# Spreading the ternary quantisation steps of a fused Perceiver kernel over more tiles of its attention loop

## The chip, the cores and the metric

The kernel runs on the 8 cores of one Trainium2 chip. Each core computes 64 of the 128 latent rows of one of four batch items. The cores exchange nothing. The time is device microseconds (us) of the slowest core; lower is better. Engines: TensorE (PE, its weight loads PEld), VectorE (DVE), ScalarE (ACT), GpSimd (POOL), SyncE (SP, which issues most transfers).

## The reference, cut to what matters

Six residual blocks follow each other. `x` is (4, 128, 128), the context (4, 2048, 128).

```
x = x + L0_xattn(ctx, layernorm(x))   # 16 heads of 64, 2048 masked context keys + 128 latent keys
x = x + L0_attn(layernorm(x))         # causal, squared softplus
x = x + L0_ffn(layernorm(x))          # 8 experts, top 2, and a shared one
x = x + L1_xattn(layernorm(x), ctx)   # one head over the raw context
x = x + L1_attn(layernorm(x))         # 16 heads, position bias
x = x + L1_ffn(layernorm(x))          # ternary expert weights
```

The last block quantises its weights (8 experts and a shared one, W1 and W2) to three values per row before it uses them:

```
scale = clip(mean(abs(W), -1), 1e-5, None)
w_q   = clip(round(W / scale), -1, 1) * scale
```

These weights depend on no activation. They are needed only at the very end of the kernel.

## The kernel before

**The long loop.** The first block takes more than half of the time. It runs over 68 tiles: 4 passes (one for 4 heads each) of 17 key tiles (`KT`), the latent tile first, then the 16 context tiles. `place(n)` gives pass and key tile of tile n; below, the position of a tile in its pass is (n - 1) mod 17, from 0 to 16. A tile is:

- TensorE: `scores(n + 3)`, three matmuls of 512 columns into `ps_s` (high and low parts of split float32 numbers); then `values(n)`, three more into `ps_o`, from `probl` and `probh`.
- ScalarE: `expo`, the exponential from `ps_s` to `prob` (L977), and `high`, the rounded high part `probh` (L983).
- VectorE or GpSimd: `low`, the rest `probl` = `prob` - `probh` (L391). `low_engine(n)` says which: VectorE for even tiles up to 51 and for the last three (66 to 68), GpSimd for the others. So in passes 1 to 3 they alternate, and in pass 4 GpSimd makes tiles 52 to 65. This is as it was after the change, too.

`prob`, `probh` and `probl` have three buffers. `values(n)` waits for `low(n)`.

**The next pass's maxima.** While pass k runs, the row maxima of the scores of pass k + 1 are found: steps ("Q", "max", "lat", "mT") and the output steps "y" of the pass before, put at positions by `mx_slots`. TensorE writes each into one of three banks `mx`, VectorE reads it (L1228 for a maximum), and the bank is free again. In the second and third pass the two Q steps are at position 1, the y steps at 2 and 3, the 16 maxima and "lat" (L1232, L1235: the negated maximum `nm`) at 4 to 10, "mT" (TensorE turns `nm`, L591; VectorE adds it to a row, L1240) at 11, and the two row steps (L414, L1207, into one row of `Qh` and `Ql`) at 12 and 13. `scores` of the next pass's first two tiles wait for them (`m_rows`). The fourth pass has only its y steps, at positions 2 and 3.

**Order on VectorE.** Each engine runs its instructions strictly in the order of its program. In iteration n VectorE's program has: `low(n + 2)`, if it is VectorE's; the steps of `mx_slots`; a row step; and last what `SETUP_SLOTS[n - 1]` holds:

```
for step in beside(n - 1):
    setup(*step)
```

**The ternary steps.** `TERNARY` has 22 of them, all on VectorE: 2 "scale" (a reduction of 128x2304, L1147, and two or three small instructions, L1149, L1150, L1153), 9 "steps" (three instructions L1159: two of 128x128, one of 128x256), 2 "clip" (one instruction of 128x2304, L1168) and 9 "scaled" (three instructions L1161, as in "steps"). They work in place in `w1q` and `w2q`, which SP's transfers fill at the start. The next reader is TensorE, in the part behind the loop, which waits for `c_tern` of 9. `QUIET` keeps these steps out of the queues of the other engines. They issue no transfer.

**Behind the loop.** The sums go through L992 (ScalarE) and two y steps into `xs`, and the other five blocks follow, a chain of small steps, with warming matmuls (`keep_warm`) in its waits.

Of the kernel before, what the change touches and what calls it, by code (L numbers as in the profile page):

```python
# [31 lines left out]
KT = CT + 1  # L32
H, DH = 16, 64
NQ = 4
# [16 lines left out]

TERNARY = [("scale", 0), ("scale", 1)] + [("steps", i) for i in range(9)] + [("clip", 0), ("clip", 1)] + [("scaled", i) for i in range(9)]

WVO_ORDER = [0, 2, 4, 6, 1, 3, 5, 7]
MAX_FILLS = 3
GAP_FILLS = 2
SETUP_SLOTS = ([[("wvo", i)] for i in WVO_ORDER[MAX_FILLS + GAP_FILLS:]] + [[] for _ in range(MAX_FILLS + GAP_FILLS)] + [[("rel", 0)]]
               + [[] for _ in range((NQ - 1) * KT - 9)]
               + [TERNARY[len(TERNARY) * i // (KT - 4):len(TERNARY) * (i + 1) // (KT - 4)] for i in range(KT - 4)])
SETUP_STEPS = sum(SETUP_SLOTS, [])  # L60
QUIET = {"rel", "scale", "steps", "clip", "scaled"}
QUERY_FILLS = [("wq", i) for i in range(2)]
# [5 lines left out]
         + [(w, i) for i in range(1, 5) for w in ("w1T", "w2T")])  # L68
SETUP_FILLS = QUERY_FILLS + KEY_FILLS + VALUE_FILLS + [("wvo", i) for i in WVO_ORDER[:MAX_FILLS + GAP_FILLS]] + [s for s in SETUP_STEPS if s[0] not in QUIET] + TURNS
assert len(SETUP_SLOTS) <= TILES  # L70


def setup_fill(name, i):

    return SETUP_FILLS.index((name, i)) + 1
# [6 lines left out]
def pass_steps(k):  # L82
    keys = [("key", 0, HELD)] if k == 0 else []
    return ([("Q", k, i) for i in range(2)] + keys + [("max", k, i) for i in range(4 * QH)]
            + [("lat", k, 0), ("mT", k, 0)])
# [25 lines left out]
def halves(steps):  # L111
# [4 lines left out]
BESIDE_MAXIMA = {("max", 0, i): step for i, step in  # L116
                 zip((0, 2, 5, 7, 10, 12, 15), VALUE_FILLS + [("wvo", i) for i in WVO_ORDER[:MAX_FILLS]])}
GAP_STEPS = pass_steps(1)[:GAP]


def fetching():

    steps = list(GAP_STEPS)
    for i in range(GAP_FILLS):
        steps.insert(2 * i + 2, ("wvo", WVO_ORDER[MAX_FILLS + i]))
    return steps
# [34 lines left out]
def build(nc, A, out):  # L161
    with ExitStack() as ctx:
# [211 lines left out]
        def tl_wait_done(eng, fill):  # L374

            eng.wait_ge(tl_free, fill)
# [79 lines left out]
        def _(pe):  # L456
# [3 lines left out]
            def setup(name, i):  # L460
# [20 lines left out]
                elif name == "wvo":  # L481
                    if i == WVO_ORDER[0]:
                        tl_wait_done(pe, setup_fill("wv", 3))
# [1156 lines left out]
```

## Time and profile before

| | |
|---|---|
| median of 3 runs | 266.04 us (265.74 to 267.03) |
| span of the profiled execution, slowest core (core 0) | 264.4 us |
| spans of the eight cores | 260.8 to 264.4 us |
| busy share of the span: PE, DVE, ACT, POOL | 89%, 67%, 54%, 28% |
| tiles 1 to 68, by TensorE's `values` (core 0) | some 49 to 182 us |
| pass 2, pass 3 | some 79 to 112, 112 to 145 us |
| pass 4 | some 145 to 182 us |

The span is the time from the first to the last instruction in one execution of core 0; the median of the runs lies 1.6 us over it. Matmul rows overlap: the time between the starts of two of them is what a matmul costs. The time of an instruction on VectorE also overlaps the next one's by up to 0.08 us, so that two maxima that took 0.69 us each start 0.61 us apart.

### The profile page before, as it was taken

Reading aid. Unit: us, or ns where it says so; the run is one execution under the profiler, and the core shown is the slowest. Engines: PE = TensorE matmul, PEld = TensorE weight load, DVE = VectorE, ACT = ScalarE, POOL = GpSimd, SP = SyncE. Lnnn points to the kernel's source line nnn. Section 1 sums busy time; section 2 is a strip of 40 time slices with the busy share of each in tenths; the row PEclk is TensorE's granted clock in tenths of the full one; section 3 lists DMA queues with packets and bytes.
Section 4 is the critical chain, followed back from the end, with each engine's and each line's share of the span. In section 5 each row is a group of like instructions: output and inputs, shape, how many; then the busy total and the mean of one; then the engine's idle time right before and its main releaser. Section 6 shows DMA issues by size and latency. Waiting matters only on the chain.

```text
span 264.4 us, 3985 instructions; the slowest of 8 cores (260.8 to 264.4 us)
## 1 busy us (share of the span) xinstructions
PE 236.1 (89%) x1368; PEld 171.3 (65%) x1377; DVE 177.8 (67%) x488; ACT 143.1 (54%) x263; POOL 74.1 (28%) x82
## 2 busy tenths in 40 slices
PE   7398987999999999999999999728989999888994
PEld 2177666678777887678877888516546837454484
DVE  4096987258772798826988999993444853695554
ACT  2348638767779766687667979601281133242120
POOL 4031450313744133233234879200000000000200
PEclk9779999799999999999999999956999999999999
DMA  6999530000000000002700000003000000000000
GB/s 91 275 204 266 204 123 36 4 0 0 0 0 2 2 2 0 1 0 84 255 0 0 4 0 1 0 0 89 2 0 2 4 0 0 0 2 0 0 2 5
DMA packets 6819, 11.00 MB, mean 42 GB/s; under 512 B 752, under 2 KB 4496, under 8 KB 6544
## 3 DMA queue, kind: packets, MB, share of 16 engines
q1 hardware_dynamic: 6368, 10.11, 13.7%
q10 hardware_dynamic: 432, 0.64, 0.9%
q8 instruction: 11, 0.18, 0.3%
q14 instruction: 8, 0.07, 0.1%
HBM read 10.72 MB, written 0.03 MB: 41 GB/s over the span
## 4 chain that ended last, share of the span: by engine, by line
PE 61%; DVE 24%; ACT 6%; DMA 4%; issue 2%; POOL 1%; ACTq 0%; DVEq 0%
PE mx L458 20%; PE ps_o L458 18%; PE ps_s L458 15%; PE setup L458 6%; DMA arena<-in_Wq 4%; DVE w1q L1159 3%; DVE w2q L1159 2%; DVE tern L1147 2%; DVE probl L391 2%; DVE w1q L1161 1%; DVE Ql L1207 1%; ACT prob L977 1%; ACT probh L983 1%; DVE Qh L414 1%; DVE arena L1464 1%
## 5 line engine op out<-in xcount | busy, mean ns | idle before, releaser
L391 POOL TENSOR_TENSOR probl<-prob,probh 128x512 fp32r<-128x512 f32 x40 | 54.1, 1355 | 73.0 <-ACT probh L983 72.5
L983 ACT CAST probh<-prob 128x512 fp32r<-128x512 f32 x68 | 42.2, 620 | 17.3 <-PE ps_o L458 15.7
L977 ACT ACTIVATE prob<-ps_s,maskb 128x512 f32<-128x512 f32 x68 | 46.8, 689 | 8.7 <-PE ps_s L458 7.9
L1228 DVE CUSTOM_DVE_ANT_0 junk<-mx,maskrow 128x512 bf16<-128x512 f32 x64 | 41.4, 687 | 5.2 <-PE mx L458 5.0
L458 PE MATMUL ps_o<-warm 128*128 128x512 bf16 x115 | 32.4, 399 | 1.9 <-POOL warm L1549 1.5
L458 PE MATMUL ps_o<-probl,xh 128*128 128x512 f32 x64 | 27.3, 427 | 6.9 <-DVE probl L391 6.9
L391 DVE TENSOR_TENSOR probl<-prob,probh 128x512 fp32r<-128x512 f32 x28 | 20.2, 725 | 19.3 <-ACT probh L983 19.2
L458 PE MATMUL ps_s<-Ql,xTh 128*128 128x512 f32 x68 | 28.1, 414 | 2.6 <-ACT prob L977 1.6
L458 PE MATMUL mx<-xTh,Qh 128*128 128x512 f32 (+1 forms) x80 | 26.9, 386 | 1.3 <-DVE Ql L1221 0.9
L458 PE MATMUL ps_s<-Qh,xTl 128*128 128x512 f32 x68 | 27.2, 400 | 0.0
L458 PE MATMUL ps_s<-Qh,xTh 128*128 128x512 f32 x68 | 27.0, 398 | 0.0
L1579 POOL TENSOR_TENSOR lrs<-lve,half 64x1 f32<-64x1 f32 (+1 forms) x7 | 3.8, 546 | 80.2 <-DVE lve L1306 80.2
L458 PE MATMUL ps_o<-probh,xl 128*128 128x512 f32 x64 | 26.0, 406 | 0.0
L458 PE MATMUL ps_o<-probh,xh 128*128 128x512 f32 x64 | 25.9, 404 | 0.0
L458 PEld LDWEIGHTS ps_o<-probl,xh 128*128 128x128 f32 x64 | 12.4, 193 | 11.3 <-DVE probl L391 8.3
L458 PEld LDWEIGHTS ps_o<-warm 128*128 128x128 bf16 x124 | 11.2, 101 | 12.3 <-issue 3.8
L458 PEld LDWEIGHTS mx<-xTh,Qh 128*128 128x128 f32 x80 | 14.2, 188 | 6.0 <-DVE Ql L1221 1.2
L458 PEld LDWEIGHTS ps_s<-Ql,xTh 128*128 128x128 f32 x68 | 12.8, 188 | 7.7 <-ACT prob L977 2.8
L458 PEld LDWEIGHTS ps_s<-Qh,xTh 128*128 128x128 f32 x68 | 12.9, 190 | 3.1
L458 PEld LDWEIGHTS ps_s<-Qh,xTl 128*128 128x128 f32 x68 | 12.9, 189 | 2.4
L458 PEld LDWEIGHTS ps_o<-probh,xh 128*128 128x128 f32 x64 | 12.5, 195 | 2.9
L458 PEld LDWEIGHTS ps_o<-probh,xl 128*128 128x128 f32 x64 | 12.5, 195 | 2.3
(298 smaller groups left out, 386.9 us busy)
## 6 DMA issues: line engine op xcount, KB each, us to landing
w2q<-in_w SPq DMA_DIRECT2D x1, 1152.0 KB, 13.2
arena<-in_Wkv SPq DMA_DIRECT2D x2, 512.0 KB, 11.2
xf<-in_ctx SPq DMA_DIRECT2D x2, 512.0 KB, 11.9
xf<-in_ctxT SPq DMA_DIRECT2D x1, 1024.0 KB, 4.8
wkT<-in_ctx SPq DMA_DIRECT2D x1, 1024.0 KB, 6.4
wsq<-in_squares SPq DMA_DIRECT2D x1, 648.0 KB, 9.6
prob<-in_swiglu_out SPq DMA_DIRECT2D x1, 576.0 KB, 4.2
arena<-in_Wq ACTq DMA_DIRECT2D x1, 512.0 KB, 10.3
```

The source lines that it names most:

```text
L391: eng.tensor_tensor(probl[:, n % 3, :], prob[:, n % 3, :], probh[:, n % 3, :].bitcast(F32), ALU.subtract).then_inc(s_pl[low_engine(n)], 1)
L414: return (eng.copy if k == 0 else eng.tensor_copy)(Qh[0:1, k % 2, :, v, :], low_row[:, v, :, :]).then_inc(m_high, 1)
L458: return pe.matmul(o, l, r, start=start, stop=stop)
L977: act.activation(prob[:, n % 3, :], ps_s[n % 2][:, :], ACT.Exp, bias=maskb[:, i:i + 1]).then_inc(s_exp, 1)
L983: act.copy(probh[:, n % 3, :], prob[:, n % 3, :]).then_inc(s_ph, 1)
L1147: link(dve.tensor_reduce(s2[:, 0, :], w[:, :].rearrange("p (t d) -> p t d", d=width), AX.X, ALU.add, apply_absolute_value=True))
L1159: ins = dve.tensor_scalar(a, a, s2[:, 1, j:j + 1], MAGIC, ALU.mult, ALU.add)
L1161: ins = dve.tensor_scalar(a, a, -MAGIC, s2[:, 2 if s2 is tern[1] else 0, j:j + 1], ALU.add, ALU.mult)
L1207: dve.tensor_tensor(Ql[0:1, k % 2, :, v, :], low_row[:, v, :, :], Qh[0:1, k % 2, :, v, :].bitcast(F32), ALU.subtract).then_inc(m_rows, 1)
L1228: mx_done(dve.tensor_tensor_reduce(junk[:, MX_NUMBER[step] % MXB, :], mx[:, :], maskrow[:, 512 * c:512 * c + 512], 1.0, -3.0e38, ALU.add, ...
L1464: ins = dve.scalar_tensor_tensor(a, a, rc[:, c:c + 1], relB[:, 4 * g + n4, :], ALU.mult, ALU.add)
L1579: pool.tensor_tensor(lrs[0:rows, :], lve[0:rows, :], half[0:rows, 0:1], ALU.pow).then_inc(ln_rstd, 1)
```

## The change

The ternary steps move from the slots of tiles 52 to 64 to those of tiles 13 to 63 (the first step falls at tile 15). No instruction is added or removed. No other engine's program changes.

```diff
+SPREAD = (NQ - 1) * KT
 ...
-               + [[] for _ in range((NQ - 1) * KT - 9)]
-               + [TERNARY[len(TERNARY) * i // (KT - 4):len(TERNARY) * (i + 1) // (KT - 4)] for i in range(KT - 4)])
+               + [[] for _ in range(3)]
+               + [TERNARY[len(TERNARY) * i // SPREAD:len(TERNARY) * (i + 1) // SPREAD] for i in range(SPREAD)])
```

Worked out, one step a tile (position in its pass in brackets):

```
scale 0, 1      tiles 15 (14), 17 (16)
steps 0 to 8    tiles 19 (1), 22 (4), 24 (6), 26 (8), 29 (11), 31 (13), 33 (15), 36 (1), 38 (3)
clip 0, 1       tiles 40 (5), 43 (8)
scaled 0 to 8   tiles 45 (10), 47 (12), 50 (15), 52 (0), 54 (2), 57 (5), 59 (7), 61 (9), 63 (11)
```

Before, one or two steps stood at each of tiles 52 to 64: scale 0 at 52, both clips at 59, scaled 7 and 8 at 64.

## Rows read from the trace of the kernel before

**Rows 1.** The page's slices (40 of 6.6 us): busy tenths, TensorE's granted clock in tenths.

```profile
PE   7398987999999999999999999728989999888994
...
DVE  4096987258772798826988999993444853695554
...
PEclk9779999799999999999999999956999999999999
```

**Rows 2.** Timeline of TensorE, end of pass 4: start, duration, instruction, [idle before <- releaser].

```profile
169.79 0.39 PE L458 MATMUL ps_o<-probh,xh 128*128 128x512 f32 x1
176.84 0.79 PE L458 MATMUL ps_o<-probl,xh 128*128 128x512 f32 x1 [6.66 <-DVE probl L391]
...
181.05 0.63 PE L458 MATMUL ps_o<-probh,xh 128*128 128x512 f32 x1
```

**Rows 3.** Timeline of VectorE, pass 4.

```profile
144.69 2.53 DVE L1147 TENSOR_REDUCE tern<-w1q 128x18 f32<-128x2304 f32 x1
...
168.72 1.36 DVE L1168 TENSOR_SCALAR w1q<-w1q 128x2304 f32<-128x2304 f32 x1
...
171.51 0.48 DVE L1161 TENSOR_SCALAR w1q<-w1q,tern 128x128 f32<-128x128 f32 x2
...
172.17 0.48 DVE L1161 TENSOR_SCALAR w1q<-w1q,tern 128x128 f32<-128x128 f32 x2
...
176.09 0.69 DVE L391 TENSOR_TENSOR probl<-prob,probh 128x512 fp32r<-128x512 f32 x1
```

**Rows 4.** Timeline of GpSimd and of ScalarE, pass 4.

```profile
156.11 11.11 POOL L391 TENSOR_TENSOR probl<-prob,probh 128x512 fp32r<-128x512 f32 x8 [1.00 <-ACT probh L983]
...
170.27 0.62 ACT L983 CAST probh<-prob 128x512 fp32r<-128x512 f32 x1
```

**Rows 5.** Instructions on the tile `tern`: durations in ns, least/median/most, first and last start.

```profile
L1159 DVE TENSOR_SCALAR w1q<-w1q,tern x18: 273/275/1378, 151.8 to 168.1; 128x128 f32<-128x128 f32 x18
L1161 DVE TENSOR_SCALAR w1q<-w1q,tern x18: 281/282/285, 171.5 to 177.5; 128x128 f32<-128x128 f32 x18
L1159 DVE TENSOR_SCALAR w2q<-w2q,tern x9: 340/344/1398, 153.3 to 168.3; 128x256 f32<-128x256 f32 x9
...
L1147 DVE TENSOR_REDUCE tern<-w2q x1: 2555/2555/2555, 147.8 to 147.8; 128x9 f32<-128x2304 f32 x1
```

**Rows 6.** Stretches: length, then busy us (and instructions) of each engine, clock, DMA.

```profile
91.90:105.40 13.50, 13.25 (x61) 10.47 (x60) 12.82 (x38) 8.77 (x15) 4.53 (x4) 1.00 0.01 1
124.80:138.60 13.80, 13.56 (x61) 10.73 (x59) 12.85 (x38) 9.08 (x15) 4.94 (x4) 1.00 0.43 147
...
176.00:178.00 2.00, 1.16 (x3) 0.83 (x3) 2.00 (x8) 0.00 (x0) 0.00 (x0) 0.50 0.00 0
```

**Rows 7.** Timelines of VectorE, GpSimd and TensorE among the maxima of pass 2.

```profile
93.14 0.69 DVE L1228 CUSTOM_DVE_ANT_0 junk<-mx,maskrow 128x512 bf16<-128x512 f32 x1
93.75 0.69 DVE L1228 CUSTOM_DVE_ANT_0 junk<-mx,maskrow 128x512 bf16<-128x512 f32 x1
...
93.15 1.29 POOL L391 TENSOR_TENSOR probl<-prob,probh 128x512 fp32r<-128x512 f32 x1 [2.86 <-ACT probh L983]
...
94.98 0.63 PE L458 MATMUL mx<-xTh,Qh 128*128 128x512 f32 x2
```

**Rows 8.** Timelines of VectorE and TensorE at the end of pass 1.

```profile
77.98 0.68 DVE L1207 TENSOR_TENSOR Ql<-low_row,Qh 1x512 fp32r<-1x512 f32 x1
...
79.36 1.01 DVE L391 TENSOR_TENSOR probl<-prob,probh 128x512 fp32r<-128x512 f32 x1 [0.69 <-ACT probh L983]
...
82.36 0.40 PE L458 MATMUL mx<-probl,xh 128*128 128x512 f32 x1
```

**Rows 9.** Timeline of TensorE: its waits for the row chain, ends of passes 2 and 3.

```profile
105.36 1.03 PE L458 MATMUL mx<-con,nm 128*1 128x128 f32 x8 [0.25 <-DVE nm L1235]
...
112.07 0.47 PE L458 MATMUL ps_s<-Ql,xTh 128*128 128x512 f32 x1 [0.52 <-DVE Ql L1207]
...
144.90 0.47 PE L458 MATMUL ps_s<-Ql,xTh 128*128 128x512 f32 x1 [0.19 <-DVE Ql L1207]
```

## The prediction

> **What bounds the kernel now.** I read the page's slices first, then the list of waits, then the timelines of each engine around what these two showed. The slices [rows 1] show TensorE at nine tenths nearly throughout the loop, so the loop is TensorE's, but for one slice of seven and one of two tenths at the end of pass 4; VectorE is full there, and in the same slices the granted clock falls to 5 and 6 tenths. The list of waits puts the hole down to `probl` on VectorE. The timeline places it: TensorE ends a matmul at 170.18 us and starts the next at 176.84 after 6.66 us of waiting for VectorE's low part [rows 2]. That is `low(66)`, the first of the three low parts that VectorE makes in pass 4. Its input was not late: ScalarE had finished even the last high part, of tile 68, at 170.89 [rows 4]. VectorE was late, because its program has `low(66)` behind seven of the nine "scaled" steps. It started on the ternary work at 144.69 and was busy with it (and with two y steps between) up to `low(66)` at 176.09 [rows 3]. So some 31 us of VectorE's program were put into a pass that takes TensorE some 26 us. All eight cores have this wait, with 6.65 or 6.66 us.
>
> **What is removed.** After the change only scaled 3 to 8 stand in pass 4, six groups of three instructions; VectorE has nothing else there until `low(66)` than two y steps, so it waits for ScalarE and not the other way round. TensorE's cadence in pass 4 is 0.233 us a matmul (169.55 to 169.79 and so on). Nine matmuls are left at 170.18; the first would start at 170.02, the seventh needs `low(68)`, which can start at 170.92 and takes 0.61, so 171.55; the last then ends at some 172.5. Before it ended at 181.68 [rows 2]. **Gain 9.2 us**: the 6.92 of waits (6.66 and one of 0.26), and the rest because the nine matmuls ran at a granted clock of 0.50, the level of 1.2 GHz [rows 6], where they cost 0.43 us each and not 0.233. The clock came back at 184 us. The two y steps and the first matmuls behind the loop ran slow too; I take 0.5 us for them (the eight y matmuls spread over 1.77 us where eight took 1.05 in the loop give 0.7; a part is behind other waits). Bounds 0 and 1. In pass 4 nothing new comes up close behind: GpSimd makes eight low parts in 11.11 us, 1.39 each [rows 4], against 1.40 for six matmuls, as before.
>
> **What is added to passes 1 to 3, by steps.** Uncontended prices: a reduction 2.5 us and some 0.6 for its small instructions; a group of "steps" or "scaled" 0.65 (groups start at 171.51 and 172.17, 0.66 apart [rows 3]); a clip 1.36. A second price comes from the neighbour. The same three instructions take at least 273 ns and 340 ns, but up to 1378 and 1398 ns while GpSimd works; those of L1161, all after GpSimd's last low part, never more than 285 [rows 5]. The long ones end just after one of GpSimd's instructions ends. So a group that meets one of GpSimd's low parts under way waits for its end, up to 1.3 us, once a group, as GpSimd has only one low part in some 3.9 us in these passes [rows 7]. The reductions did not wait. (The Trainium skill, SBUF — State Buffer, section "Who interferes with whom", has it so: a `tensor_scalar` in a two-port mode and a GpSimd instruction hold one port pair for their whole length and the later one blocks, while a `tensor_reduce` never does. The trace agrees, 1378 against 273 ns. Without that rule the sum would be 3 us lower, 259.2; with it, it is the one below.)
>
> Where does VectorE have room? Among the maxima, positions 4 to 10, it is busy 12.82 of 13.50 us in pass 2 and 12.85 of 13.80 in pass 3 [rows 6]: idle 0.68 and 0.95. TensorE is full there as well, at 13.25 and 13.56, and cannot catch up. Three banks let VectorE be late by some 0.85 us: the second matmul of the pair at 94.98 goes into the bank of the maximum read from 93.75 to 94.36 [rows 7]. What exceeds the room reaches TensorE at "mT", which waits for `nm` already [rows 9], so being late at `nm` is being late for good. I followed each step in the timeline.
>
> - Tiles 15 and 17, the scales: VectorE is free at 78.59 [rows 8], the first takes until 81.65, and `low(18)` comes then instead of at 79.36, done at 82.3 to 82.65 where TensorE wants it at 82.36. **0.3**. The second ends at some 86.0, and `low(20)` at 86.7 against 87.27, where TensorE wants it. Steps 0 at tile 19 goes into a gap.
> - Pass 2, tiles 22, 24, 26: the first arrives at 93.75 and meets GpSimd's low part (93.15 to 94.44 [rows 7]), 1.2; the others as I place them just after GpSimd, 0.65 each. 2.5 less the 0.7 idle, **1.7** (1.6 followed in steps). Steps 4 at tile 29 delays the row chain by 0.3, but the row step then ends with GpSimd's low part as it does now. Steps 5 and 6 have room.
> - Pass 3, tiles 38, 40, 43: steps 8 meets GpSimd, 1.4, clips 1.5 and 1.4; 4.3 less 0.95, **3.35**. Scaled 0 at tile 45 stands behind `nm` and ahead of the row sum that waits for TensorE for 0.5 us: **0.1**. Scaled 1 at tile 47 meets GpSimd's low part and pushes the second row step, on which TensorE waits at 144.90 [rows 9]: **0.5**.
>
> Together 5.9 us. Queued behind each moved step are the low part of the next even tile and the next maximum; the low parts have 2 us and more to spare except where named, the maxima 0.85. Behind scaled 2 there is nothing. SP's transfers stand behind the same semaphores as before; only the last comes earlier with the last low part.
>
> **Sum**, against the profiled span: 264.4 - 9.2 - 0.5 + 5.9 = 260.6; the runs' median is 1.6 above the span, so **262.2 us**. Bounds of the added part: with no meeting of the two engines (3 x 0.65 - 0.68) + (0.65 + 2 x 1.36 - 0.95 - 0.79, the idle before pass 3's first maximum) = 2.9, so 259.2; with a full wait of 1.3 us at each of the six groups among the maxima, at the four of the row chains' ends and the scales, some 17, so 273. I take the value followed step by step, as it uses the places that GpSimd's low parts really have.
>
> **Rivals.**
>
> 1. *The spread work is nearly hidden.* It would be so if TensorE had slack among the maxima that its busy rows don't show (matmul ends are modelled), or the new lateness turned the steps away from GpSimd's low parts. For: a stretch such as 98.93 to 99.40 has two maxima together, and the banks absorb 0.85 a time. Against: idle of 0.7 and 0.95 against 2.0 and 3.4 of bare work. Adds 1 to 3: 257.3 to 259.3. Chance 0.15.
> 2. *The port decides, and the kernel is slower.* Each late step moves the next one relative to GpSimd's low parts. If nearly all 13 groups and clips of passes 2 and 3 wait a whole low part, 13 x 1.3 = 17 less what falls into gaps (five of the 13 are outside the maxima and the row chains), the added part is some 10 to 14, and the time 266.3 to 270.3. It decides from 9.7 on: 3.8 us of waits more than I have, three full ones. For: they are in lockstep in pass 4, where nearly each group there took 2.8 us. Against: there GpSimd works without a gap; in passes 2 and 3 it is busy for a third (4.53 of 13.50 [rows 6]). That one mechanism at half its strength gives 264.7 to 266.3. Chance 0.07 for slower by over 0.5%, 0.08 for the half.
> 3. *The change doesn't do what it says*: another wait takes the place of the removed one at the end of pass 4, so that TensorE still stops, with ScalarE or GpSimd as releaser, for 4 us or more. ScalarE spends 1.40 us a tile there, no more than TensorE, and GpSimd 1.39; a halt would need one of them late by several tiles. Time 265 to 268. Chance 0.03.
>
> The forecast has 0.67; its own range is 259.3 to 264.7 (added 3.0 to 8.4).
>
> **How the numbers follow.** The measurement can tell 0.5%, 1.3 us, so the borders are 264.7 and 267.4. Faster: 0.67 + 0.15, and nothing of the rest: 0.82. Same: 0.08, half of rival 3, and the lower edge of rival 2: 0.10. Slower: 0.08. The range that leaves out no more than 0.2: from 258.6, within rival 1, to 265.5, within the half of rival 2.
>
> **What would show it.** (1) No wait of TensorE above 0.5 us between 165 us and the sums, `low(66)` right behind its high part, and the clock at 1.00 over that stretch. (2) The loop's passes 2 and 3 longer: from 33.0 to some 34.8 and from 33.0 to some 37, with waits of `mx` matmuls for VectorE's L1228, and VectorE without idle time at positions 4 to 10. (3) Among L1159 and L1161 in passes 2 and 3 some of 0.5 to 1.5 us, each ending with a low part of GpSimd, and none where GpSimd is idle. (4) Pass 4 at 1.40 us a tile. The prediction is wrong in its sign if passes 2 and 3 grow by more than 9 us together, and in its size if the clips cost TensorE nothing, or if the tail behind the loop, which I leave as it is, changes by more than 1 us.

## The result: no gain, 0.5% slower

| | before | changed |
|---|---|---|
| median, 20 runs each, us | 266.3 (264.61 to 268.35) | 267.9 (266.09 to 270.34) |
| ratio of the changed kernel to the one before | | 1.005 (95% interval 1.0026 to 1.0073) |
| span of the profiled execution, slowest core, us | 264.4 | 264.3 |
| spans of the eight cores, us | 260.8 to 264.4 | 261.4 to 264.3 |

I had forecast 262.2 us, faster. The wait at `low(66)` is gone, as forecast; the spread steps cost as much as it or a little more, nearly all of it in passes 2 and 3. Some runs were in a slower state of the chip; every ratio in this document is of the other runs, so it is not quite the quotient of the medians.

The spans are equal although the runs differ, because the start of the kernel varies by a few us from core to core and execution to execution. So I measure the loop from within: the start of ScalarE's exponential of tile n, less that of tile 16, on core 0. It repeats within 0.1 us over cores and kernels as long as nothing changes. The wait at `low(66)` comes behind the exponential of tile 68, so this table shows only what was added; what was removed shows behind it.

| exponential of tile | 20 | 24 | 31 | 36 | 39 | 48 | 53 | 68 |
|---|---|---|---|---|---|---|---|---|
| before, us | 6.00 | 13.77 | 27.89 | 37.87 | 42.20 | 61.14 | 70.70 | 94.34 |
| changed, us | 6.01 | 14.63 | 29.85 | 40.85 | 45.19 | 66.71 | 79.82 | 105.01 |
| late by | 0.0 | 0.9 | 2.0 | 3.0 | 3.0 | 5.6 | 9.1 | 10.7 |

On cores 1 to 5 the last is 9.2, on core 7 it is 10.7 and on core 6 11.8; the difference is a matter of the clock, below. From the exponential of tile 68 to the end, core 0 took 94.9 us before and takes 85.4 now: 9.5 us less.

The page's slices, the rows that answer to [rows 1]:

```profile
PE   7498987999999999899888789998989999888994
...
DVE  4195987357789999876999923944444853695554
...
PEclk9769999999999999999999979999999999999999
```

The hole at slice 26 is gone and with it the low clock there. In its place slices 16 and 19 to 23, counted from 0, are less full, and slice 23 has a clock of 7 tenths.

TensorE's timeline, all its waits of over 0.2 us between the end of pass 1 and the sums (start, duration, instruction, [idle before <- releaser]), against [rows 2, 9]:

```profile
81.90 0.50 PE L459 MATMUL mx<-probl,xh 128*128 128x512 f32 x1 [0.58 <-DVE probl L392]
...
95.26 0.50 PE L459 MATMUL mx<-xTh,Qh 128*128 128x512 f32 x1 [0.27 <-DVE mxs L1229]
...
99.75 0.50 PE L459 MATMUL mx<-xTh,Qh 128*128 128x512 f32 x1 [0.27 <-DVE mxs L1229]
...
106.87 1.03 PE L459 MATMUL mx<-con,nm 128*1 128x128 f32 x8 [1.05 <-DVE nm L1236]
...
113.82 0.47 PE L459 MATMUL ps_s<-Ql,xTh 128*128 128x512 f32 x1 [0.51 <-DVE Ql L1208]
...
128.92 0.50 PE L459 MATMUL mx<-xTh,Qh 128*128 128x512 f32 x1 [0.62 <-DVE mxs L1229]
...
134.19 0.50 PE L459 MATMUL mx<-xTh,Qh 128*128 128x512 f32 x1 [0.73 <-DVE mxs L1229]
...
143.72 1.03 PE L459 MATMUL mx<-con,nm 128*1 128x128 f32 x8 [0.63 <-DVE nm L1236]
...
152.78 0.47 PE L459 MATMUL ps_s<-Ql,xTh 128*128 128x512 f32 x1 [2.73 <-DVE Ql L1208]
```

The waits among the maxima, at banks that VectorE still reads, are the ones I had followed. The last is not: 2.73 us for a row step of one partition. VectorE's and GpSimd's timelines just ahead of it:

```profile
144.83 1.27 DVE L1241 TENSOR_TENSOR low_row<-qrow,mx 1x512 f32<-1x512 f32 x2
146.03 0.41 DVE L415 CAST Qh<-low_row 1x512 fp32r<-1x512 f32 x1
146.47 1.80 DVE L1208 TENSOR_TENSOR Ql<-low_row,Qh 1x512 fp32r<-1x512 f32 x1
148.20 0.47 DVE L1162 TENSOR_SCALAR w1q<-w1q,tern 128x128 f32<-128x128 f32 x2
148.59 0.33 DVE L1162 TENSOR_SCALAR w2q<-w2q,tern 128x256 f32<-128x256 f32 x1
148.86 0.67 DVE L392 TENSOR_TENSOR probl<-prob,probh 128x512 fp32r<-128x512 f32 x1
149.46 1.50 DVE L415 CAST Qh<-low_row 1x512 fp32r<-1x512 f32 x1
150.99 1.65 DVE L1208 TENSOR_TENSOR Ql<-low_row,Qh 1x512 fp32r<-1x512 f32 x1
...
146.44 1.29 POOL L392 TENSOR_TENSOR probl<-prob,probh 128x512 fp32r<-128x512 f32 x1 [4.29 <-ACT probh L984]
149.24 1.43 POOL L392 TENSOR_TENSOR probl<-prob,probh 128x512 fp32r<-128x512 f32 x1 [1.51 <-ACT probh L984]
150.84 1.26 POOL L392 TENSOR_TENSOR probl<-prob,probh 128x512 fp32r<-128x512 f32 x1 [0.16 <-ACT probh L984]
```

Three times VectorE's row step comes just after the start of one of GpSimd's low parts (146.47 after 146.44, 149.46 after 149.24, 150.99 after 150.84), and each time it ends 0.3 to 0.5 us after that low part. Where they don't meet, L1208 takes 0.68 us [rows 8] and L415 0.41.

### The profile page after: what moved, and what is told of

Its sections match the earlier page's. It is cut to its first block, busy times and chain, and to the rows that moved or that the text cites. A ratio compares the mean times of both kernels' runs of the same rounds, so it can differ in the third digit from the quotient of the medians.

```text
span 264.3 us, 3985 instructions; the slowest of 8 cores (261.4 to 264.3 us)
## 1 busy us (share of the span) xinstructions
PE 237.2 (90%) x1368; PEld 170.2 (64%) x1377; DVE 180.6 (68%) x488; ACT 143.3 (54%) x263; POOL 74.8 (28%) x82
## 4 chain that ended last, share of the span: by engine, by line
PE 58%; DVE 26%; ACT 6%; DMA 4%; issue 3%; POOL 1%; ACTq 0%; DVEq 0%
PE mx L459 18%; PE ps_o L459 17%; PE ps_s L459 15%; DVE junk L1229 6%; PE setup L459 6%; DMA arena<-in_Wq 4%; DVE probl L392 4%; DVE Ql L1208 2%; DVE Qh L415 1%; ACT probh L984 1%; DVE low_row L1241 1%; ACT prob L978 1%; DVE tern L1148 1%; DVE arena L1465 1%; POOL lrs L1580 1%
## 5 line engine op out<-in xcount | busy, mean ns | idle before, releaser
L392 POOL TENSOR_TENSOR probl<-prob,probh 128x512 fp32r<-128x512 f32 x40 | 54.9, 1374 | 81.4 <-ACT probh L984 81.1
L1229 DVE CUSTOM_DVE_ANT_0 junk<-mx,maskrow 128x512 bf16<-128x512 f32 x64 | 41.2, 686 | 3.5 <-PE mx L459 3.4
L459 PE MATMUL mx<-xTh,Qh 128*128 128x512 f32 (+1 forms) x80 | 28.3, 395 | 3.5 <-DVE mxs L1229 1.9
L459 PE MATMUL ps_o<-probl,xh 128*128 128x512 f32 x64 | 26.7, 417 | 0.1
```

The costliest lines, as they stand in the source:

```text
L392: eng.tensor_tensor(probl[:, n % 3, :], prob[:, n % 3, :], probh[:, n % 3, :].bitcast(F32), ALU.subtract).then_inc(s_pl[low_engine(n)], 1)
L459: return pe.matmul(o, l, r, start=start, stop=stop)
L1229: mx_done(dve.tensor_tensor_reduce(junk[:, MX_NUMBER[step] % MXB, :], mx[:, :], maskrow[:, 512 * c:512 * c + 512], 1.0, -3.0e38, ALU.add, ...
```

## The experiments

All kernels but one keep all 22 steps, and, but for one that also changes `low_engine`, only the tiles of the steps differ. The edits are written in a table by tile, which stands in the place of the slices of `TERNARY`; where nothing else is said they are against the changed kernel.

**How much there is to gain.** The quantisation left out; TensorE waits for the loaded weights instead. The output then lacks it.

```diff
-TERNARY steps at tiles 15 to 63
-                    pe.wait_ge(c_tern, 9)
+                    pe.wait_ge(d_l1, 32)
```

> This kernel leaves the ternary quantisation out altogether (all 22 steps; the weights stay as loaded). It gives the price of the ternary work on VectorE, wherever it stands. Theory A (the gain at the end of pass 4 is real, and the spread work lost more than it in passes 2 and 3): TensorE has no wait at low(66), the loop ends at some 172.5 us in the frame of the profile before, and the time is 9.7 us under before, ratio 0.964 (0.960 to 0.968). Rival B (the wait at low(66) hid something else of nearly the same length, so that its removal gives little anywhere): ratio 0.985 or more.

Ratio to before 0.962 (0.957 to 0.968), 256.5 us. The exponential of tile 68 comes at 94.28, as before, and TensorE goes through the end of the loop without a wait of more than 0.1 us. Theory A holds: the wait and what follows from it are worth 10 us.

**The two groups between the row steps of pass 3.**

```diff
-    45: [("scaled", 0)], 47: [("scaled", 1)],
+    51: [("scaled", 0), ("scaled", 1)],
```

> The changed kernel, with scaled 0 and 1 moved from tiles 45 and 47 to tile 51, behind the two row steps of pass 3. Theory A (these two groups make the row steps L1208, L415, L1208 start just after GpSimd's low parts, so that they take 1.80, 1.50 and 1.65 us; TensorE waits 2.73 us for them and then runs for some 3 us at the lower clock): the wait of 2.73 us falls to 0.5 or less, the three take 0.7, 0.4 and 0.7 us, the clock stays at 1.00 in pass 4, and the time is 3.5 to 4.5 us under the changed kernel, ratio to before some 0.990 (0.986 to 0.994). Rival C (all of the loss comes from bare work among the maxima; the row steps are late because everything is late): the wait stays above 1.5 us, ratio 1.002 to 1.005.

Ratio 0.991 (0.987 to 0.995), 264.4 us. Two cores of this one execution show what decides. Timelines of VectorE and GpSimd and the wait of TensorE, core 0:

```profile
146.65 1.84 DVE L1227 TENSOR_TENSOR Ql<-low_row,Qh 1x512 fp32r<-1x512 f32 x1
...
146.64 1.30 POOL L411 TENSOR_TENSOR probl<-prob,probh 128x512 fp32r<-128x512 f32 x1 [4.27 <-ACT probh L1003]
...
151.39 0.47 PE L478 MATMUL ps_s<-Ql,xTh 128*128 128x512 f32 x1 [1.13 <-DVE Ql L1227]
```

and core 1:

```profile
147.99 0.68 DVE L1227 TENSOR_TENSOR Ql<-low_row,Qh 1x512 fp32r<-1x512 f32 x1
...
147.99 1.84 POOL L411 TENSOR_TENSOR probl<-prob,probh 128x512 fp32r<-128x512 f32 x1 [4.28 <-ACT probh L1003]
...
151.57 0.48 PE L478 MATMUL ps_s<-Ql,xTh 128*128 128x512 f32 x1 [0.20 <-DVE Ql L1227]
```

The same two instructions start within 0.01 us of each other. On core 0 GpSimd is first and VectorE takes 1.84 us; on core 1 VectorE is, takes 0.68, and GpSimd has the 1.84. GpSimd's delay costs nothing here: TensorE waits 0.20 us on core 1 and 1.13 on core 0. So the wait falls to what theory A said on seven cores (0.17 to 0.22 us on cores 1 to 7), and stays at 1.1 on core 0; rival C is out. In the kernel before, VectorE was first by 0.01 us at the first row step of pass 3 and by 0.03 or 0.04 at the second, on all cores, and so I never saw the other outcome there:

```profile
141.32 0.68 DVE L1207 TENSOR_TENSOR Ql<-low_row,Qh 1x512 fp32r<-1x512 f32 x1
...
141.34 1.83 POOL L391 TENSOR_TENSOR probl<-prob,probh 128x512 fp32r<-128x512 f32 x1 [3.89 <-ACT probh L983]
```

The traces of all kernels in this document, eight cores each, have 368 such pairs, L1207 (whatever its line there) and one of GpSimd's low parts within 0.06 us of each other. In the 323 where VectorE's start is the earlier or the same, it took 0.68 us and GpSimd 1.78 to 1.92. In the 41 where it is later by 0.007 us or more, it took 1.78 to 1.84 and GpSimd 1.28 to 1.30. There is no exception; in the four between, VectorE still went first.

**One of the two groups at a time.**

```diff
-    45: [("scaled", 0)],        (first kernel)     -    47: [("scaled", 1)],        (second)
+    51: [("scaled", 0)],                           +    51: [("scaled", 1)],
```

> The changed kernel with only scaled 0 moved, from tile 45 to 51; scaled 1 stays at 47, between the two row steps of pass 3. Theory A (whichever of VectorE and GpSimd starts first holds the other up; scaled 1 pushes the second row step behind the starts of GpSimd's low parts of tiles 51 and 52): the first L1208 takes 0.7 or 1.8 us, as it falls, but L415 and the second L1208 still take 1.5 and 1.6 us, TensorE's wait stays above 1.5 us; ratio to before 1.000 to 1.005. Rival C2 (scaled 0, the group ahead of the row sum, starts the whole delay): the wait falls to 0.5 us or less, ratio 0.990.

> The changed kernel with only scaled 1 moved, from tile 47 to 51; scaled 0 stays at 45. Theory A: L415 of the second row step comes ahead of GpSimd's low part of tile 51 and takes 0.4 us, the L1208 behind it meets the start of that low part within 0.05 us and takes 0.7 or 1.8 us; TensorE's wait falls from 2.73 to between 0.2 and 1.6 us; ratio to before 0.990 to 0.995. Rival C2: the wait stays above 2 us, ratio 1.003.

Scaled 0 moved: ratio 1.006 (1.003 to 1.010), a little above what was expected, and TensorE's wait 2.89 us on the slowest core. Scaled 1 moved: 0.992 (0.988 to 0.997), the wait 1.13 us on the slowest core, with both L1208 at 1.8 us and L415 at 0.41. Seven cores are like that; on core 0 VectorE came first at the second L1208, which took 0.68 us, and TensorE has no wait of 0.1 us there. So theory A: scaled 1, 0.65 us of work, is what pushes the second row step into two of GpSimd's low parts.

**More work on VectorE, but nothing to meet.** VectorE also makes the low parts of tiles 49 and 51.

```diff
-    return 0 if n % 2 == 0 and n <= (NQ - 1) * KT or n > TILES - 3 else 1
+    return 0 if n % 2 == 0 and n <= (NQ - 1) * KT or n > TILES - 3 or n in (49, 51) else 1
```

> The changed kernel, its 22 steps where they are, but VectorE makes the low parts of tiles 49 and 51 too, so that GpSimd does nothing while the row steps of pass 3 run. VectorE has 1.2 us more work there, the two engines nothing to meet. Theory A (the waits at the shared access are the cost, not the work): the two L1208 take 0.7 us and the L415 0.4, TensorE's wait falls from 2.73 us to 1.0 or less, though VectorE has more to do; ratio to before 0.991 to 0.996. Rival C (work on VectorE is the cost): the wait grows by 1.2 us, to 3.9, ratio 1.007.

Ratio 0.984 (0.977 to 0.991), 262.4 us, from only three runs; the ratio is below what either theory expected. VectorE and TensorE, core 0:

```profile
147.25 0.41 DVE L435 CAST Qh<-low_row 1x512 fp32r<-1x512 f32 x1
147.70 0.68 DVE L1228 TENSOR_TENSOR Ql<-low_row,Qh 1x512 fp32r<-1x512 f32 x1
148.31 0.47 DVE L1182 TENSOR_SCALAR w1q<-w1q,tern 128x128 f32<-128x128 f32 x2
...
149.56 0.41 DVE L435 CAST Qh<-low_row 1x512 fp32r<-1x512 f32 x1
150.01 0.68 DVE L1228 TENSOR_TENSOR Ql<-low_row,Qh 1x512 fp32r<-1x512 f32 x1
...
150.83 0.47 PE L479 MATMUL ps_s<-Ql,xTh 128*128 128x512 f32 x1 [0.68 <-DVE Ql L1228]
```

All row steps at their bare price and the wait down from 2.73 to 0.68, with 1.2 us more on the very engine that was late. Rival C, which wanted 3.9, falls. Tile 53 comes at 77.59 us and not at 79.82, on the other cores within 0.1 us of that: the waiting, not the work, made up 2.2 of the 2.8 us that were lost here. (The Trainium skill, SBUF — State Buffer, section "Who interferes with whom", says that an instruction of VectorE with two SBUF inputs contends with a GpSimd one that reads SBUF, and "Issue order, not op shape, decides who blocks". Both agree with the pair of cores above, 0.68 and 1.84 us for one instruction. I had applied the section to the ternary groups alone.)

**The maxima, pass by pass.**

```diff
-    22: [("steps", 1)], 24: [("steps", 2)], 26: [("steps", 3)],       (pass 2)
+    33: [("steps", 1), ("steps", 6)], 34: [("steps", 2)], 35: [("steps", 3)],
```

```diff
-    36: [("steps", 7)], 38: [("steps", 8)], 40: [("clip", 0)], 43: [("clip", 1)],       (pass 3)
+    34: [("steps", 7), ("steps", 8)], 35: [("clip", 0), ("clip", 1)],
```

> The changed kernel, with steps 1, 2 and 3 moved from tiles 22, 24 and 26 (among the maxima of pass 2) to tiles 33, 34 and 35 (behind them). Theory A (work among the maxima is paid in full, less VectorE's idle time there): the turn of nm in pass 2 comes 2.0 us earlier than in the changed kernel, relative to the start of pass 2, and the time falls by 1.5 to 2.5 us if the rest is unmoved against GpSimd's low parts, ratio to before some 0.997; how the row steps of pass 3 then fall is left open, it can add or take 2 to 4 us more. Rival D (the three banks absorb these groups, and the lateness at nm in pass 2 is of tiles 15 to 19): nm comes no more than 0.7 us earlier.

> The changed kernel with steps 7 and 8 moved from tiles 36 and 38 to 34, and both clips from tiles 40 and 43 (among the maxima of pass 3) to tile 35. Theory A (work among the maxima is paid in full less the idle time there): the 2.6 us that pass 3's maxima add in the changed kernel, between the exponentials of tiles 39 and 48, fall to 0.3 or less; the delay at the second row step of pass 3 stays, since scaled 0 and 1 are where they were, or changes as the starts of the two engines fall. Ratio to before 0.993 to 0.999. Rival D (the lateness comes from steps 7 at the Q step and from the y steps behind it, not from the clips): 1.5 us or more stay between tiles 39 and 48.

Pass 2 cleared: tile 36 comes at 38.97 and not 40.85, 1.9 us earlier (2.0 expected), and no wait for VectorE's L1229 is left before `nm`. The rest is unmoved, the wait for the row step in pass 3 still 2.74; ratio 1.000 (0.996 to 1.004), on the weak side of what 1.9 us should give. Pass 3 cleared: between tiles 39 and 48 it takes 19.1 us (before 18.9, changed 21.5), so 2.4 of the 2.6 us are gone, and tile 53 comes 3.2 us earlier; the row steps still wait, 2.74 us; ratio 0.995 (0.991 to 0.999). Theory A holds in both, rival D in neither.

**Nothing but the scales moved**, against the kernel before:

```diff
-    52: [("scale", 0)], 53: [("scale", 1), ("steps", 0)],
+    16: [("scale", 0)], 18: [("scale", 1)], 53: [("steps", 0)],
```

> The kernel before with only the two scales moved, to tiles 16 and 18; the other 20 steps stay at tiles 53 to 64. Theory A (the 7 us of the scales are more than the lateness of low(66), and groups that now meet GpSimd earlier cost more but stop costing when its last low part ends): low(66) comes at most 1 us later than TensorE wants it, ratio 0.966 to 0.975. Rival E (in pass 4 the groups advance in lockstep with GpSimd's low parts, 2.8 us each, so that starting earlier only makes more of them slow): low(66) is still 4 to 6 us late, ratio 0.98 to 0.99.

Ratio 1.0005 (0.997 to 1.004): nothing. Both missed; rival E was nearer. VectorE and TensorE in pass 4, core 2:

```profile
147.65 0.34 DVE L1172 TENSOR_SCALAR w2q<-w2q,tern 128x256 f32<-128x256 f32 x1
152.68 0.17 DVE L1261 RECIPROCAL rl<-mx 128x2 f32<-128x2 f32 x1 [4.70 <-PE mx L471]
...
164.81 1.57 DVE L1172 TENSOR_SCALAR w1q<-w1q,tern 128x128 f32<-128x128 f32 x2
166.31 1.38 DVE L1172 TENSOR_SCALAR w2q<-w2q,tern 128x256 f32<-128x256 f32 x1
...
177.15 0.80 PE L471 MATMUL ps_o<-probl,xh 128*128 128x512 f32 x1 [6.65 <-DVE probl L404]
```

Of the 7 us that were freed VectorE spent 4.70 waiting for the y step of tile 54, behind which the groups of tiles 54 and on are queued, and the rest in slower groups. From 158 us on three instructions take 2.8 us, two of GpSimd's low parts, until GpSimd ends. The first clip then starts 93.5 us after the exponential of tile 16 (169.03 less 75.58), just as in the kernel before (168.72 [rows 3] less 75.18).

**The groups ahead of that y step**, with the scales at 16 and 18:

```diff
+    52: steps 0 to 5, 53: steps 6 to 8 and both clips, 56: scaled 0 and 1, 57 to 63: scaled 2 to 8, one each
```

> The scales at tiles 16 and 18, all nine groups of steps and both clips at tiles 52 and 53, ahead of pass 4's y steps, on which VectorE sat idle for 4.7 us when only the scales were moved; scaled 0 to 8 at tiles 56 to 63. Corrected theory (in pass 4 a group costs 1.5 to 2.8 us as long as GpSimd works, whatever stands where, and 0.65 after its last low part): VectorE has no idle time in pass 4, but only some 9 of 18 groups are done when GpSimd ends; low(66) is late by 4 to 6 us instead of 6.65; ratio 0.985 to 0.997, less gain if the y steps come so late that they hold banks. Rival (the idle 4.7 us were the whole reason why moving the scales brought nothing): low(66) late by 2 us or less, ratio 0.97 to 0.98.

Ratio 1.0035 (0.9996 to 1.0073), not better. VectorE has no idle time, but nine groups and two clips take from 143.9 to 169.0 us, and the y steps come so late that TensorE waits for their bank, on core 0:

```profile
170.04 1.23 PE L469 MATMUL mx<-wvo,ol 128*128 128x129 f32 x4 [5.28 <-DVE xs L1261]
```

It waits no longer for `low(66)` there, though that comes at 176.90, 9 us after GpSimd's last low part. The cause that the expectation names holds (eight of the nine groups take 1.8 or 2.9 us each and a clip 2.3, while GpSimd works), its ratio missed, as I had left the banks as an afterthought.

**All steps in VectorE's gaps.**

```diff
+    16: scale 0, 18: scale 1, 33: steps 0 and 1, 34: steps 2, 35: steps 3 and 4, 36: steps 5,
+    50: steps 6, 51: steps 7, 52: steps 8 and clip 0, 53: clip 1, 54 to 59: scaled 0 to 5, one each,
+    66: scaled 6, 7 and 8
```

> All steps where VectorE idles: the scales at tiles 16 and 18 (each behind a low part), steps 0 to 5 at tiles 33 to 36, steps 6 to 8, the clips and scaled 0 to 5 at tiles 50 to 59, scaled 6 to 8 behind low(68). None stands at positions 2 to 13 of passes 1 to 3. Theory A: no wait of TensorE over 0.5 us for VectorE in passes 2 and 3, low(66) no more than 1 us late, time 8 to 9.5 us under before, ratio 0.968 (0.963 to 0.975). Rival C (moved work costs about its own length wherever it stands in passes 1 to 3, since TensorE and VectorE are coupled everywhere): scales and six groups cost some 10 us there, ratio 0.995 to 1.005.

> The kernel of the run with all steps in VectorE's gaps once more, for a narrower interval: ratio to before 0.967 again (0.963 to 0.971).

Ratio 0.967 (0.961 to 0.973), and again 0.969 (0.964 to 0.974); 258.4 and 258.1 us. Tile 53 comes at 70.83, 0.1 us after the kernel before, tile 68 at 94.50. The scale at tile 16 instead of 15 stands behind `low(18)`, not ahead of it, and the 0.9 us at tile 24 are gone. At the end, VectorE of core 6:

```profile
170.96 0.47 DVE L1177 TENSOR_SCALAR w1q<-w1q,tern 128x128 f32<-128x128 f32 x2
171.35 0.34 DVE L1177 TENSOR_SCALAR w2q<-w2q,tern 128x256 f32<-128x256 f32 x1
171.61 1.28 DVE L407 TENSOR_TENSOR probl<-prob,probh 128x512 fp32r<-128x512 f32 x2
173.21 0.69 DVE L407 TENSOR_TENSOR probl<-prob,probh 128x512 fp32r<-128x512 f32 x1 [0.31 <-ACT probh L999]
173.81 0.48 DVE L1177 TENSOR_SCALAR w1q<-w1q,tern 128x128 f32<-128x128 f32 x2
```

The last groups follow the last low part, in a gap of 2.3 us before the sums' y steps. This kernel is 3.2% faster than the one before and holds most of what there was (0.962 with no ternary work at all).

## Why the prediction was wrong

The forecast was -9.2 - 0.5 + 5.9. The last term failed: it came to 9.2 us on the cores that kept their clock, and to 10.7 on core 0.

- **The gain**, "9.2 us" and 0.5 for the slow start behind it: right. From tile 68's exponential to the first matmul of the sums core 0 takes 3.6 us and not 12.6, so 9.0, and from there to the end 81.8 and not 82.3, so 0.5. The run without the steps has 3.6 and 81.8 as well.
- **Scales at the end of pass 1**, 0.3: too small. I had placed `low(18)` right, but not that it would meet GpSimd's low part of 80.00 us; it took 1.41 us (lines below). TensorE waited 0.58 (81.90), and 0.9 us had come together by tile 24. Up to the turn of `nm` in pass 2 the kernel is late by 2.75 us (106.87 less 73.94, tile 16's exponential, against 105.36 less 75.18), where I had 2.0; the 0.6 that the scales cost more are most of the difference.
- **Maxima of passes 2 and 3**, 1.7 and 3.35: right in mechanism and size. From one turn of `nm` to the next the delay grows by 3.6 us (143.72 against 138.61, the same way), of which 0.2 are the row chain of pass 2; so 3.4 where I had 3.35. Clearing pass 2's maxima gave back 1.9, clearing pass 3's 3.2. Scaled 0, for which I had 0.1, cost nothing that shows: tile 53 comes at 79.74 without it and at 79.82 with it.
- **"Scaled 1 at tile 47 meets GpSimd's low part and pushes the second row step": 0.5. This step failed.** It cost 2.8 us (9.12 at tile 53 less 6.35 at `nm`). I had charged GpSimd's low parts to the moved groups only. But the row steps and VectorE's own low parts meet them too, for as long: scaled 1 itself met none (0.47 and 0.33 us), it pushed others into them. With both groups away, or with GpSimd quiet, 1.6 to 2.8 us of this come back (tile 53 at 78.20 and 77.06 on cores 0 and 1, and at 77.59).
- **Missing from the sum: the clock**, 1.5 us on core 0. Behind the wait of 2.73 us core 0 has eight matmuls that start 0.43 us apart and not 0.233; the granted clock of that stretch is 0.50, the level of 1.2 GHz. Core 7 lost 1.5 us in the same way and core 6, whose clock had fallen before the wait ended, 2.7 us. Cores 1 to 5, with the same wait, kept 2.4 GHz there. As the time is the slowest core's, it counts in part.

GpSimd and VectorE, core 0, at `low(18)`:

```profile
80.00 1.29 POOL L392 TENSOR_TENSOR probl<-prob,probh 128x512 fp32r<-128x512 f32 x1 [1.42 <-ACT probh L984]
80.43 1.41 DVE L392 TENSOR_TENSOR probl<-prob,probh 128x512 fp32r<-128x512 f32 x1
```

Timeline of TensorE, core 0, behind the wait of 2.73 us, and that stretch of it (length, then busy us and instructions of each engine, clock, DMA):

```profile
154.61 0.63 PE L459 MATMUL ps_s<-Ql,xTh 128*128 128x512 f32 x1
155.04 0.63 PE L459 MATMUL ps_s<-Qh,xTl 128*128 128x512 f32 x1
155.46 0.63 PE L459 MATMUL ps_s<-Qh,xTh 128*128 128x512 f32 x1
...
154.00:156.00 2.00, 2.00 (x6) 1.51 (x6) 0.00 (x0) 1.07 (x2) 0.40 (x1) 0.50 0.00 0
```

and of core 1:

```profile
152.78 0.40 PE L459 MATMUL ps_s<-Ql,xTh 128*128 128x512 f32 x1
153.01 0.40 PE L459 MATMUL ps_s<-Qh,xTl 128*128 128x512 f32 x1
153.25 0.40 PE L459 MATMUL ps_s<-Qh,xTh 128*128 128x512 f32 x1
...
154.00:156.00 2.00, 2.00 (x10) 1.64 (x9) 0.00 (x0) 1.99 (x4) 1.45 (x2) 1.00 0.00 0
```

Together 2.75 + 3.6 + 2.8 + 1.5 = 10.7 us on core 0, against 9.5 gained; the ratio says 1.3 us slower. Without the clock the two would be level: from tile 16's exponential to the end cores 1, 2 and 5, whose granted clock stays at 1.00, take 188.8 to 188.9 us, and took 188.8 to 189.2 before. Cores 0, 3, 4 and 7 take 190.3 to 190.4 (3 and 4 lost their 1.5 us behind the loop) and core 6 191.6. So of the 3.8 us of gain that I forecast in vain, 2.3 went to the row steps, and it was the clock that turned the sign in this execution.

Of my rivals the second, "the port decides", named the mechanism and its time (266.3 and more), at 0.07; it looked for it in the moved groups, but among the maxima the waits (of steps 1, 2, 3, 8 and clip 0; clip 1 met nothing) came to only 1.4 us in all, the longest in a group that took from 93.36 to 94.52 us, 1.16 instead of 0.65. The range missed the median of 267.9 by 2.4 us.

What stays open: how far the start of one engine can be set against the other's so that the favourable order holds on all cores. I tried no kernel that orders L1208 and GpSimd's low part by a semaphore. Nor does any run show what decides on which cores the clock falls behind such a wait: it fell on 3 of 8 in this execution, and on 7 of 8 in the one with pass 2 cleared.

## What to carry to other kernels

Work moved out of a late queue is free only in gaps of the engine that receives it, and a gap is what lies between two of its waits, not its idle share over a pass: 22 steps spread evenly made the loop 10.7 us longer than without them (9.2 on the cores that kept their clock), and the same steps in the gaps 0.2 (core 0, tile 68 at 105.01 and 94.50 against 94.28). Where two engines exclude each other, count the meetings of every instruction behind the moved one, not only those of the moved one itself; an order that is favourable by 0.01 us can turn with any change ahead of it, and on some cores only. And ask whether the wait removed was for work, or for a lockstep that any amount of freed time falls into, as when moving 7 us of scales gained nothing.

## What the runs showed of the hardware

- One instruction of a single partition (1x512) waited out a low part of 128 partitions on GpSimd, 1.80 to 1.84 us for 0.68; started 0.01 us earlier it ran in 0.68 and GpSimd's low part took 1.84 instead of 1.30. In 368 such pairs the turning point lies between 0.006 and 0.007 us.
- With GpSimd's low parts back to back, VectorE gets one or two of its short `tensor_scalar` instructions through per low part: three that take 0.27, 0.27 and 0.34 us elsewhere took 2.8 us.
- The same wait of 2.73 or 2.74 us of TensorE went with the lower clock on cores 0, 6 and 7 and not on cores 1 to 5 of one execution. It cost 1.5 us on two of the three and 2.7 on the third.
